# A two-layer routed network on one core: another order for the first layer's last four token tiles, its last routing group and the weight splits around them

## The chip, the cores and the metric

One Trainium2 chip, of which the program uses one core. The metric is the device time of one execution in microseconds (us). Runs of the same program agree within about 0.3%. A core has a matmul engine (PE, with its weight loads shown as PEld), a vector engine (DVE), an activation engine (ACT), a general engine (POOL, also called GpSimd) and a sequencer that issues transfers (SP). Each engine runs its own list of instructions strictly in the order in which they were written; they wait for each other through semaphores.

## The reference

The input is 2048 tokens of width 512 (4 batches of 512). Two layers run one after the other; each gates the tokens with a decaying two-way scan along the channels ("conditioning") and then adds a mixture of experts and a shared network.

```
# layer 0
h      = rmsnorm(sigmoid(x) * scan0(fside) * (0.8 + 0.2*tf))
logits = h @ router_w                    # 8 experts, the best 2 are taken
x      = x + sum_k p_k * expert_k(h) + shared(h)     # inner width 256
# layer 1
g      = sigmoid(x) * scan1(fside) * (0.8 + 0.2*tf)
logits = g @ gate_w.T                    # 32 experts, the best 6, 512 places each
x      = x + sum_k p_k * expert_k(g) + shared(g)     # inner width 352
```

`scanL` is, for each batch and channel, a sum with decay taken forward and backward over the positions, the numerator divided by the denominator. All products of the network are done as float16 pairs: a value is split into a high half and a low half, and three products (high by high, high by low, low by high) are added.

## The kernel before

The whole order of work is one generator, `stages()`, that yields pairs such as `("logit", 12)`. Every engine's program walks the same list and emits what it has for that name, so the generator alone sets the order on each of the five engines. There is no scheduler and no framework; the engines wait only through the semaphores written in the functions.

The tokens are 16 tiles of 128 (`f` = 0 to 15 in layer 0). The names that matter here, with the engine in brackets:

- A unit `u` of the scan is one of 32 pairs of a layer, a batch and 128 channels. `k_fwd` (DVE two scans, ACT two scalings by a gain), `k_bwd` (DVE two scans the other way), `k_den`, `k_num`, `k_rec`, `k_out` (DVE, POOL), `k_turn` (PE transposes, ACT copies out), `k_exp` (ACT), `k_load` (SP). Units 0 to 15 are layer 0's; 16 to 31 are layer 1's and run beside layer 0's experts.
- A tile: `f_tanh` (ACT), `gate` (DVE), `f_sq` (ACT square with a sum), `f_var` (DVE, then a power on POOL), `f_turn` (PE transposes, ACT copies out), `logit` (PE matmuls into one PSUM bank, DVE reads it), `f_hi` (ACT) and `f_lo` (DVE) for the two halves, `row` (SP stores the tile's rows), `x_turn` (SP, a transposing transfer).
- Routing of a group of four tiles: `r_top`, `r_red` (DVE), `r_pos` (PE), `r_copy` (DVE), `r_wts` (DVE); then `places0` (DVE: eight one-hot rows of 128 for a group), `r_count`, `table0` (PE and DVE: the list of rows of every block of an expert), `gather` (POOL, an indirect transfer of a block's rows).
- A block `n` of 128 rows: `gu_pe` (PE), `gu` (ACT tanh, two DVE products), `h_turn`, `h_low`, `down` (PE, with ACT copies out). Blocks 0 to 15 are the shared network of layer 0, 16 to 54 its experts'.
- A piece `k` of the weights: `w_load` (SP into one of two staging buffers), `w_hi` (ACT) and `w_lo` (DVE, or POOL for the pieces that are marked so). Layer 0 has 27 pieces; pieces 17 to 20 are loaded far ahead into spare room, all others go through the two staging buffers, so that a load waits for the split of the piece two before it.

Four waits matter. There is one PSUM bank for the logits, so each `logit` on PE waits until DVE has read the one before (`logits_free`). The first experts' block waits for the last split of layer 0's weights:

```
for k in last_pieces(n):
    eng.wait_ge(*low(k))
```

`gate` of tiles 12 to 15 waits for the scan's 16th unit (`eng.wait_ge(k_rt, k_ready(f))`), and `k_bwd` waits on DVE for ACT's gains of the same unit (`eng.wait_ge(k_gd, n + 1)`).

In the generator, `weights(n, upto)` stands for n times "load what may be loaded, `w_hi`, `w_lo`, load again"; `splits(n, low=False)` yields the `w_hi` alone and `low_half()` a `w_lo` that is outstanding.

Of the kernel before, what the change touches and what calls it, by code (L numbers as in the profile page):

```python
# [8 lines left out]
NT = T // P  # L9
# [25 lines left out]
R0, S1, R1, NBLK = 16, 55, 87, 215  # L35
# [80 lines left out]
def stages():  # L116
# [3 lines left out]
    def loads(n, upto):  # L120

        for _ in range(n):
            k = RING[done["load"]] if done["load"] < len(RING) else len(PIECES)
            if k < upto and done["load"] < sum(j < done["lo"] for j in RING) + 2:
                yield "w_load", k
                done["load"] += 1

    def splits(n, low=True):
        for _ in range(n):
            if done["hi"] in AHEAD or done["hi"] in RING[:done["load"]]:  # L130
                yield "w_hi", done["hi"]
                done["hi"] += 1
                if low:
                    yield from low_half()

    def low_half():
        if done["lo"] < done["hi"]:
            yield "w_lo", done["lo"]
            done["lo"] += 1

    def weights(n, upto):
        for _ in range(n):
            yield from loads(2, upto)
            yield from splits(1)
            yield from loads(2, upto)
# [11 lines left out]
    def second_half(u, piece=()):  # L157
        yield "k_den", u
        if u + 1 < 32:
            yield "k_min", u + 1  # L160
        yield "k_num", u
        if u + 1 < 32:
            yield "k_mul", u + 1
        yield from piece
        if u + 2 < 32:
            yield "k_load", u + 2
        yield "k_rec", u
# [4 lines left out]
    def turn_made():  # L172
        while made:
            u = made.pop()
            yield "k_turn", u
            if u in (19, 23):
                yield "k_store", u // 4

    def next_half():
        u, second = divmod(half[0], 2)  # L180
        if u >= 32:
            return
        half[0] += 1
        if second:
            yield from second_half(u)
            yield "k_out", u
            made.append(u)
        else:
            yield "k_fwd", u
            yield "k_bwd", u  # L190

    def after_half():

        u, second = divmod(half[0], 2)
        if second and raised[0] < u + 1 < 32:
            raised[0] = u + 1
            yield "k_exp", u + 1
# [77 lines left out]
    def split_row(i):  # L275
        yield "f_hi", i
        yield "f_lo", i
        yield "row", i
# [14 lines left out]
    yield "row", 9  # L293
    yield "x_turn", 9
    yield "x_load", 15
    for i in range(12, NT):
        yield "f_tanh", i
    yield from second_half(15, late_piece())
    yield "gu_pe", 8
    yield "k_out", 15  # L300
    yield "k_turn", 15
    yield "f_turn", 10
    yield "f_hi", 10
    yield "f_turn", 11
    yield "gu", 8
    yield "h_turn", 7
    yield "f_lo", 10
    yield "row", 10
    yield "x_turn", 10
    yield "gate", 12  # L310
    yield "gate", 13
    yield "logit", 10
    yield "gate", 14
    yield "gate", 15
    yield "logit", 11
    yield "f_turn", 12
    yield "f_sq", 12
    yield "f_turn", 13
    yield "f_sq", 13
    yield "down", 6  # L320
    yield "h_low", 7
    yield "f_sq", 14
    yield "f_sq", 15
    yield "r_top", 2
    yield "r_red", 2
    for i in range(12, NT):
        yield "f_var", i
    yield from weights(1, 27)
    yield "f_hi", 11
    yield "logit", 12  # L330
    yield "f_turn", 14
    yield "r_pos", 2
    yield "r_copy", 2
    yield "f_lo", 11
    yield "row", 11
    yield "x_turn", 11
    yield "logit", 13
    yield "f_turn", 15
    yield from weights(1, 27)
    yield "places0", 0  # L340
    yield "logit", 14
    yield from split_row(12)
    yield "x_turn", 12
    yield "places0", 1
    yield "logit", 15
    yield from weights(1, 27)
    yield "r_wts", 2
    yield "gu_pe", 9
    yield "r_top", 3
    yield "r_red", 3  # L350
    yield from split_row(13)
    yield "x_turn", 13
    yield from weights(2, 27)
    yield "r_pos", 3
    yield "r_copy", 3
    yield "gu", 9
# [1 line left out]
    yield "down", 7  # L358
    yield "h_low", 8
    yield "r_count", 0  # L360
    yield "places0", 2
    for i in (14, 15):
        yield from split_row(i)
    yield "r_wts", 3
    yield from weights(1, 27)
    yield "places0", 3
    yield "gu_pe", 10
    yield "x_turn", 14
    yield "table0", 0
    yield from weights(1, 27)  # L370
    yield "gu", 10
    yield "h_turn", 9
    yield "down", 8
    yield "h_low", 9
    for j in range(3):
        yield "gather", R0 + j
    yield from weights(1, 27)
    for n in range(11, R0):
        yield "gu_pe", n
        if n == 11:  # L380
            yield "x_turn", 15
        yield from turn_made()
        yield from next_half()
        yield "gu", n
        yield from after_half()
        yield "h_turn", n - 1
        yield "down", n - 2
        if n < R0 - 1:
            yield "h_low", n - 1
        yield from weights(1, 27)  # L390
    for n in (R0, R0 + 1):
        yield "x_turn", n
    for j in range(NB0 + 3):
# [165 lines left out]
def build(nc, xtok, fT, cst, svec, cond, rout, gatew, W0, W1, Y1):  # L559
    with ExitStack() as ctx:  # L560
# [287 lines left out]
        def _(eng):  # L848
# [111 lines left out]
            for what, n in stages():  # L960
                if what in mine:
                    mine[what](n)

        @block.gpsimd
        def _(eng):
# [91 lines left out]
            for what, n in stages():  # L1057
                if what in mine:
                    mine[what](n)

        @block.scalar
        def _(eng):
# [183 lines left out]
            for what, n in stages():  # L1246
                if what in mine:
                    mine[what](n)
# [656 lines left out]
```

## Time and profile before

| what | value |
|---|---|
| three runs | 1597.02, 1601.39, 1602.11 us (median 1601.39) |
| the profiled execution | 1600.68 us, of which the profile's span is 1598.8 us |
| busy share of the span | PE 84%, DVE 63%, ACT 46%, POOL 38% |
| mean granted PE clock | 0.944 of full speed |

The profiled execution is one more run of the same program; its span runs from the first instruction to the last one, and 1.9 us lie around it. Times in the rows below are microseconds from the start of the span. The change lies between about 208 and 320 us: before it come layer 0's scan units and most of its tiles, after it layer 0's expert blocks (316 to 514 us), and then layer 1.

### The profile page before, as it was taken

To read this page: it belongs to the slowest core of one execution; us is meant where nothing else is said; L and a number is where in the kernel's file an instruction comes from. 1 tells how busy PE (TensorE), PEld (TensorE's weight loads), DVE (VectorE), ACT (ScalarE), POOL (GpSimd) and SP (SyncE) were. 2 spreads that over 40 slices of the span, in tenths; PEclk is the share of its full clock that TensorE was granted. 3 is DMA by queue.
4 is the path that set the end of the run, shared out by engine and by line. 5 is a ranking of instruction groups with operands and counts; after the bars stand their busy time and mean duration, and the time that the engine had idled before them with its cause. 6 is when DMAs were issued, how large, how long until landed. Compare 5 with 4: busy or idle time off the path is not lost.

```text
span 1598.8 us, 23690 instructions
## 1 busy us (share of the span) xinstructions
PE 1345.1 (84%) x8220; PEld 811.5 (51%) x8220; DVE 1003.3 (63%) x1748; ACT 740.8 (46%) x1262; POOL 602.0 (38%) x466
## 2 busy tenths in 40 slices
PE   0146665599897499898898999999999999999997
PEld 0023342244443256565465666666666666666664
DVE  8999978989886558887635444444444444444222
ACT  4466653555455343343145444454444445444332
POOL 2344432543331442331023344444444444344443
PEclk9987766899999699998899999999999999999999
DMA  3557654687984867763049889899999988988665
GB/s 101 175 176 186 156 113 89 155 194 195 223 195 137 219 157 172 150 152 80 29 140 230 204 191 214 197 203 204 203 209 193 212 201 200 200 206 183 111 113 74
DMA packets 225234, 269.38 MB, mean 168 GB/s; under 512 B 149664, under 2 KB 149792, under 8 KB 224992
## 3 DMA queue, kind: packets, MB, share of 16 engines
q1 hardware_dynamic: 188464, 175.84, 43.5%
q0 software_dynamic: 36656, 92.03, 29.4%
q8 instruction: 70, 1.15, 0.3%
q14 instruction: 44, 0.36, 0.1%
HBM read 167.87 MB, written 70.32 MB: 149 GB/s over the span
## 4 chain that ended last, share of the span: by engine, by line
PE 59%; DVE 25%; issue 7%; ACT 4%; DMA 4%; POOL 1%; SPq 0%; POOLq 0%; ACTq 0%; DVEq 0%
PE psG L1788 33%; PE psO L1837 19%; DVE wkFD L1333 5%; PE psH L1805 3%; DMA ST<-W 2%; DVE wkFN L1308 2%; DVE wkFD L1304 2%; PE psX L1749 2%; DVE wkFD L1315 2%; DMA XSp<-XG 1%; DVE wkFN L1340 1%; DVE wkFD L1325 1%; DVE H L1613 1%; DVE XG L1377 1%; DVE Wlo L1594 1%
## 5 line engine op out<-in xcount | busy, mean ns | idle before, releaser
L1788 PE MATMUL psG<-Whi,XSp 128*128 128x352 f16 (+2 forms) x3000 | 673.2, 330 | 16.1 <-issue 9.7
L1788 PEld LDWEIGHTS psG<-Whi,XSp 128*128 128x128 f16 x3000 | 296.4, 100 | 217.9 <-issue 42.1
L1837 PE MATMUL psO<-Whi,HS 128*128 128x512 f16 (+1 forms) x1180 | 394.9, 387 | 0.0
L1788 PE MATMUL psG<-Wlo,XSp 128*128 128x352 f16 (+2 forms) x1500 | 389.9, 330 | 0.0
L1037 POOL DMA_INDIRECT out<-OB,posb x128 | 202.7, 1583 | 417.3 <-ACT OB L1241 408.4
L1594 DVE SCALAR_TENSOR_TENSOR Wlo<-ST,Whi 128x1088 f16<-128x1088 f32 (+1 forms) x117 | 150.9, 1291 | 225.5 <-ACT Whi L1187 217.6
L1613 DVE SCALAR_TENSOR_TENSOR H<-H,psG 128x352 f32<-128x352 f32 (+1 forms) x215 | 105.4, 490 | 240.8 <-ACT H L1206 214.0
L1837 PE MATMUL psO<-Wlo,HS 128*128 128x512 f16 (+1 forms) x590 | 228.7, 388 | 0.0
L1206 ACT ACTIVATE H<-psG 128x352 f32<-128x352 f32 (+1 forms) x215 | 95.3, 443 | 226.6 <-PE psG L1788 201.4
L1788 PEld LDWEIGHTS psG<-Wlo,XSp 128*128 128x128 f16 x1500 | 149.5, 100 | 94.1 <-issue 8.1
L1837 PEld LDWEIGHTS psO<-Whi,HS 128*128 128x128 f16 x1180 | 117.6, 100 | 120.0 <-issue 9.1
L1241 ACT ACTIVATE OB<-psO,WSL 128x512 f32<-128x512 f32 x128 | 88.1, 688 | 173.7 <-PE psO L1837 173.7
L1019 POOL DMA_INDIRECT XG<-xrows,posb x128 | 129.5, 1011 | 87.2 <-DVE posb L1525 38.7
L991 POOL TENSOR_TENSOR Wlo<-ST,Whi 128x1088 f16<-128x1088 f32 (+1 forms) x36 | 79.1, 2201 | 167.0 <-ACT Whi L1191 167.0
L1187 ACT ACTIVATE Whi<-ST 128x1088 f16<-128x1088 f32 (+1 forms) x117 | 128.5, 1099 | 20.8 <-DMA ST<-W 20.7
L1219 ACT CAST HS<-psH 128x384 f16<-128x384 f32 x160 | 75.7, 473 | 83.7 <-PE psH L1805 83.7
L1615 DVE SCALAR_TENSOR_TENSOR H<-H,psG 128x352 f32<-128x352 f32 (+1 forms) x215 | 106.4, 495 | 7.4
L979 POOL TENSOR_TENSOR wkFN<-wkFN,wkEU 128x512 f32<-128x512 f32 x32 | 40.5, 1266 | 187.2 <-DVE wkEK L1295 176.1
L1333 DVE RECIPROCAL wkFD<-wkFD 128x512 f32<-128x512 f32 x32 | 107.1, 3346 | 0.0
L1659 PE MATMUL psX<-C,wkFN 128*128 128x128 f32 x64 | 16.6, 411 | 101.5 <-DVE wkFN L1340 101.5
L1623 DVE TENSOR_TENSOR HS<-psH,HS 128x384 f16<-128x384 f32 x160 | 88.1, 550 | 15.5 <-ACT HS L1219 14.9
L1805 PE MATMUL psH<-C,H 128*128 128x128 f32 x480 | 79.3, 274 | 7.9 <-DVE H L1615 7.9
(220 smaller groups left out, 1535.7 us busy)
## 6 DMA issues: line engine op xcount, KB each, us to landing
ST<-W SPq DMA_DIRECT2D x134, 544.0 KB
ST<-W SPq DMA_DIRECT2D x23, 512.0 KB
slots<-OB SPq DMA_DIRECT2D x39, 256.0 KB
wkK<-fT SPq DMA_DIRECT2D x32, 256.0 KB
xrows<-XG SPq DMA_DIRECT2D x20, 256.0 KB, 4.4
y0rows<-x SPq DMA_DIRECT2D x8, 512.0 KB, 5.1
y0rows<-OB POOLq DMA_DIRECT2D x16, 256.0 KB, 4.3
out<-OB SPq DMA_DIRECT2D x16, 256.0 KB
```

The costliest lines, as they stand in the source:

```text
L1019: G.indirect_dma_start(out=XG[g % 3][:, 0:w], out_offset=None, in_=X[l][:, :], in_offset=bass.IndirectOffsetOnAxis(ap=idx[l][:, j:j + 1], ...
L1037: G.indirect_dma_start(out=Y1[:, :], out_offset=bass.IndirectOffsetOnAxis(ap=idx[1][:, j:j + 1], axis=0), in_=OB[o % 4][:, :], in_offset=N ...
L1187: op = A.activation(st if who == "pool" else hi, st, ACT.Copy, scale=WS)
L1206: A.activation(H32[a][:, 0:F], psG[a][0][:, 0:F], ACT.Tanh, scale=0.5 * UN).then_inc(b_tanh, 1)
L1241: A.activation(OB[o % 4][:, :], psO[bank(o)][:, :], ACT.Copy, scale=scale).then_inc(b_outa, 1)
L1333: V.reciprocal(FD[n % 2][:, :], FD[n % 2][:, :]).then_inc(k_rec, 1)
L1594: op = V.scalar_tensor_tensor(out=Wlo[:, at:at + cw], in0=st, scalar=WS, in1=Whi[:, at:at + cw], op0=ALU.mult, op1=ALU.subtract)
L1613: V.scalar_tensor_tensor(out=H, in0=H, scalar=1.0, in1=g, op0=ALU.add, op1=ALU.mult).then_inc(b_sil, 1)
L1615: V.scalar_tensor_tensor(out=H, in0=H, scalar=(-0.5, 0.5)[l] * XS * UN * UN, in1=u, op0=ALU.mult, op1=ALU.mult).then_inc(b_h, 1)
L1788: op = M.matmul(o, hx[:, x, q * P:q * P + P], w(half_, off + c, nn), start=first, stop=last)
L1805: op = M.transpose(bank_[:, q * P:q * P + P], H32[a][:, q * P:q * P + P], ident)
L1837: op = M.matmul(psO[bank(o)][:, :], hs(n)[:, x, q * P:q * P + P], columns[n](half_, off0 + q * 512, 512), start=(q == 0 and x == 0 and hal ...
```

## The change

Only `stages()` changes; the same instructions are emitted with the same waits, in another order. Lines behind the change move down by nine, so line 1130 before is line 1139 after.

```
-    for i in range(12, NT):
+    for i in range(12, 15):
         yield "f_tanh", i
...
     yield "k_out", 15
+    yield "gu", 8
+    yield "f_tanh", 15
     yield "k_turn", 15
...
-    yield "gate", 12
-    yield "gate", 13
-    yield "logit", 10
+    yield "f_sq", 12
+    yield "f_sq", 13
     yield "gate", 14
     yield "gate", 15
+    yield "logit", 10
     yield "logit", 11
     yield "f_turn", 12
-    yield "f_sq", 12
+    yield "f_sq", 14
     yield "f_turn", 13
-    yield "f_sq", 13
-    yield "down", 6
-    yield "h_low", 7
-    yield "f_sq", 14
     yield "f_sq", 15
...
+    yield "f_hi", 11
+    yield from weights(1, 27)
     yield "r_pos", 2
     yield "r_copy", 2
+    yield "logit", 13
+    yield "f_turn", 15
     yield "f_lo", 11
...
+    yield "r_wts", 2
...
+    yield "logit", 14
+    yield "places0", 0
+    yield "logit", 15
+    yield "down", 6
+    yield "h_low", 7
     yield from weights(1, 27)
-    yield "places0", 0
-    yield "logit", 14
-    yield from split_row(12)
-    yield "x_turn", 12
-    yield "places0", 1
-    yield "logit", 15
-    yield from weights(1, 27)
-    yield "r_wts", 2
-    yield "gu_pe", 9
     yield "r_top", 3
     yield "r_red", 3
...
+    yield "places0", 1
+    yield from split_row(14)
+    yield from weights(1, 27)
     yield "places0", 2
...
     yield "h_turn", 9
+    for j in range(3):
+        yield "gather", R0 + j
     yield "down", 8
     yield "h_low", 9
-    for j in range(3):
-        yield "gather", R0 + j
-    yield from weights(1, 27)
+    yield from weights(2, 27)
     for n in range(11, R0):
         yield "gu_pe", n
...
         yield from turn_made()
+        yield from splits(1, low=False)
         yield from next_half()
         yield "gu", n
         yield from after_half()
+        yield from low_half()
         yield "h_turn", n - 1
         yield "down", n - 2
...
-        yield from weights(1, 27)
+        yield from loads(2, 27)
+    yield from low_half()
```

Three places show what this does to an engine's list.

The first is ACT at tiles 12 to 15. In it `XG2,sm<-XR` are the squares (`f_sq`), `HT32<-psG01` and `OT<-psX` the copies of a turned tile (`f_turn`), `OB2<-psO0` and `HS<-psH` block 6's `down` and block 7's `h_low`, and `ex`, `et` the routing's exponentials. Before:

```order
L1154 COPY HT32<-psG01 128x512
L1130 ACTIVATE XG2,sm<-XR0 128x512
L1154 COPY OT<-psX 128x512
L1130 ACTIVATE XG2,sm<-XR1 128x512
L1235 ACTIVATE OB2<-psO0 128x512
L1224 ACTIVATE HS<-psH 128x256
L1130 ACTIVATE XG2,sm<-XR2 128x512
L1130 ACTIVATE XG2,sm<-XR3 128x512
L1160 ACTIVATE ex<-ex 128x4x8
L1162 ACTIVATE et<-et 128x4x2
```

After:

```order
L1139 ACTIVATE XG2,sm<-XR0 128x512
L1139 ACTIVATE XG2,sm<-XR1 128x512
L1163 COPY HT32<-psG01 128x512
L1139 ACTIVATE XG2,sm<-XR2 128x512
L1163 COPY OT<-psX 128x512
L1139 ACTIVATE XG2,sm<-XR3 128x512
L1169 ACTIVATE ex<-ex 128x4x8
L1171 ACTIVATE et<-et 128x4x2
```

Two squares stand ahead of the turned tiles' copies, and block 6's copy out stands no longer between the squares, but behind the two exponentials (further down).

The second is DVE between the positions of group 2 (`posb<-psG11`) and the logits of tile 14. `lg<-psG11` is the reading of a logit, `RT0<-XG1` and `RT1<-XR0` are low halves, `RT0<-iota16` the one-hot rows of `places0`, and `s1`, `et`, `s2`, `wk0` are `r_wts`. Before:

```order
L1469 COPY posb<-psG11 128x32
L1377 SCALAR_TENSOR_TENSOR RT0<-XG1,sm,RT0 128x512
L1387 TENSOR_SCALAR lg<-psG11,sm 128x8
L1535 TENSOR_TENSOR OT<-OH,posb 128x64
L1536 TENSOR_REDUCE gq<-OT 128x8
L1493 CAST gi<-gq 128x8
L1494 TENSOR_SCALAR gi<-gi 128x8
L1495 CAST gj<-gi 128x8
L1496 SCALAR_TENSOR_TENSOR qa<-gj,gq 128x8
L1543 TENSOR_SCALAR RT0<-iota16,qa,C 128x128 x8
L1387 TENSOR_SCALAR lg<-psG11,sm 128x8
```

After:

```order
L1478 COPY posb<-psG11 128x32
L1396 TENSOR_SCALAR lg<-psG11,sm 128x8
L1386 SCALAR_TENSOR_TENSOR RT0<-XG1,sm,RT0 128x512
L1457 TENSOR_REDUCE s1<-ex 128x4
L1458 RECIPROCAL s1<-s1 128x4
L1461 TENSOR_TENSOR et<-et,s1 128x4x2
L1462 TENSOR_REDUCE s2<-et 128x4
L1463 RECIPROCAL s2<-s2 128x4
L1464 TENSOR_TENSOR wk0<-et,s2 128x8
L1386 SCALAR_TENSOR_TENSOR RT1<-XR0,sm,RT1 128x512
L1396 TENSOR_SCALAR lg<-psG11,sm 128x8
```

The reading of tile 13's logits stands ahead of the low half, the group's one-hot rows no longer stand ahead of tile 14's reading, and `r_wts` has come up between the two readings.

The third is ACT where the second layer's scan starts. `Whi<-...` and `ST1<-...` are `w_hi` of the pieces 20 to 22, `wkFD0` and `wkFN0` the gains of unit 16. Before:

```order
L1235 ACTIVATE OB0<-psO0 128x512
L1224 ACTIVATE HS<-psH 128x256
L1185 ACTIVATE ST1<-ST1,rmsw 128x512 x2
L1191 CAST Whi<-ST1 128x1024
L1089 ACTIVATE wkFD0<-wkFD0,dcg 128x511
L1091 ACTIVATE wkFN0<-wkFN0,dcg 128x511
```

After:

```order
L1244 ACTIVATE OB0<-psO0 128x512
L1233 ACTIVATE HS<-psH 128x256
L1196 ACTIVATE Whi<-Wlo 128x1024
L1194 ACTIVATE ST1<-ST1,rmsw 128x512 x2
L1200 CAST Whi<-ST1 128x1024
L1194 ACTIVATE Whi<-ST0,rmsw 128x512 x2
L1098 ACTIVATE wkFD0<-wkFD0,dcg 128x511
L1100 ACTIVATE wkFN0<-wkFN0,dcg 128x511
```

Three pieces are split ahead of the gains where one was: piece 20 stood further up, and piece 22 stood behind block 9's `down`. In the loop over blocks 11 to 15 each `w_hi` has come up in the same way, from the end of its turn to ahead of the scan's gains; on DVE the `w_lo` keeps its place behind the block's `gu`.

## Rows read from the trace of the kernel before

**Rows 1.** Busy us (instructions) of PE, PEld, DVE, ACT, POOL; clock, DMA share, GB/s.

```profile
310.00:312.00 2.00, 0.00 (x0) 0.00 (x0) 2.00 (x3) 1.85 (x4) 0.00 (x0) 1.00 0.00 0
215.40:315.22 99.82, 58.78 (x300) 32.69 (x300) 79.60 (x194) 52.78 (x98) 34.24 (x29) 0.75 0.51 114
```

**Rows 2.** Chain of work that ended last, at the first experts' block: start, us, what.

```profile
314.00 1.24 DVE Wlo L1594
...
316.48 4.43 PE psG L1788 x12
```

**Rows 3.** DVE's waits from 215.4 to 315.3 us: total us, times, longest us.

```profile
DVE Wlo L1590 <- ACT Whi L1185: 5.0, 3, 2.5
DVE H L1613 <- ACT H L1206: 3.3, 1, 3.3
DVE sm L1369 <- ACT XG L1130: 2.9, 2, 2.3
DVE wkFD L1315 <- ACT wkFD L1089: 2.1, 1, 2.1
DVE RT L1377 <- ACT RT L1147: 1.5, 1, 1.5
DVE posb L1469 <- PE psG L1713: 0.8, 1, 0.8
...
DVE Wlo L1594 <- ACT Whi L1187: 0.8, 1, 0.8
```

**Rows 4.** DVE's timeline: start, duration, instruction, idle time before it and its end.

```profile
218.70 0.42 DVE L1613 SCALAR_TENSOR_TENSOR H<-H,psG 128x256 f32<-128x256 f32 x1 [3.33 <-ACT H L1206]
...
223.56 0.23 DVE L1387 TENSOR_SCALAR lg<-psG,sm 128x8 f32<-128x8 f32 x1 [0.79 <-PE psG L1690]
...
253.24 2.14 DVE L1590 SCALAR_TENSOR_TENSOR Wlo<-Wlo,rmsw,Whi 128x512 f16<-128x512 f32 x2 [2.51 <-ACT Whi L1185]
...
274.19 1.22 DVE L1304 TENSOR_TENSOR_SCAN wkFD<-dec,wkEK 128x512 f32<-128x512 f32 x1
```

**Rows 5.** ACT's timeline at unit 15's copy and ahead of unit 16's gains.

```profile
216.12 0.69 ACT L1108 ACTIVATE RT<-psX,cs 128x512 f32<-128x512 f32 x1 [1.30 <-PE psX L1659]
...
272.28 0.38 ACT L1216 ACTIVATE HS<-psH 128x256 f16<-128x256 f32 x1 [12.01 <-PE psH L1801]
...
275.60 1.33 ACT L1185 ACTIVATE ST<-ST,rmsw 128x512 f32<-128x512 f32 x2
...
277.91 0.72 ACT L1089 ACTIVATE wkFD<-wkFD,dcg 128x511 f32<-128x511 f32 x1
```

**Rows 6.** PE's timeline: tile 11's logits, and the matmuls of `table0`.

```profile
221.68 1.84 PE L1690 MATMUL psG<-rw,OT 128*128 128x8 f32 x8 [3.13 <-issue]
...
270.52 1.23 PE L1737 MATMUL psG<-RT 128*128 128x39 f16 x32 [10.66 <-DVE RT L1564]
```

**Rows 7.** POOL's and DVE's timelines: a split on POOL and the scan beside it.

```profile
289.73 2.31 POOL L991 TENSOR_TENSOR Wlo<-ST,Whi 128x1024 f16<-128x1024 f32 x1 [0.21 <-ACT Whi L1191]
...
290.75 2.37 DVE L1304 TENSOR_TENSOR_SCAN wkFD<-dec,wkEK 128x512 f32<-128x512 f32 x1
```

**Rows 8.** DVE's timeline: a low half, and the one-hot rows of groups 0 and 1.

```profile
233.10 2.10 DVE L1377 SCALAR_TENSOR_TENSOR RT<-XG,sm,RT 128x512 f16<-128x512 f32 x1 [1.51 <-ACT RT L1147]
...
236.58 3.81 DVE L1543 TENSOR_SCALAR RT<-iota,qa,C 128x128 f16<-128x128 f16 x8
...
242.43 1.87 DVE L1543 TENSOR_SCALAR RT<-iota,qa,C 128x128 f16<-128x128 f16 x8
```

**Rows 9.** Two splits on POOL that fall on the instructions of rows 8.

```profile
232.53 2.13 POOL L991 TENSOR_TENSOR Wlo<-ST,Whi 128x1024 f16<-128x1024 f32 x1 [0.71 <-ACT Whi L1191]
237.54 2.13 POOL L991 TENSOR_TENSOR Wlo<-ST,Whi 128x1024 f16<-128x1024 f32 x1 [2.89 <-ACT Whi L1191]
```

**Rows 10.** SP's issue of piece 23's load, and ACT's split that waits for it.

```profile
283.07 0.34 SPq L939 DMA_DIRECT2D ST<-W  x1
...
287.51 1.06 ACT L1187 ACTIVATE ST<-ST 128x1024 f32<-128x1024 f32 x1 [1.16 <-DMA ST<-W]
```

More of the change, by code:

```diff
@@ L304, in stages @@
     yield "f_turn", 11
-    yield "gu", 8
     yield "h_turn", 7
+    yield "gate", 12
+    yield "gate", 13
     yield "f_lo", 10
@@ L309, in stages @@
     yield "x_turn", 10
-    yield "gate", 12
-    yield "gate", 13
-    yield "logit", 10
+    yield "f_sq", 12
+    yield "f_sq", 13
     yield "gate", 14
     yield "gate", 15
+    yield "logit", 10
     yield "logit", 11
     yield "f_turn", 12
-    yield "f_sq", 12
+    yield "f_sq", 14
     yield "f_turn", 13
-    yield "f_sq", 13
-    yield "down", 6
-    yield "h_low", 7
-    yield "f_sq", 14
     yield "f_sq", 15
+    yield "f_var", 12
+    yield "f_var", 13
     yield "r_top", 2
     yield "r_red", 2
-    for i in range(12, NT):
-        yield "f_var", i
-    yield from weights(1, 27)
-    yield "f_hi", 11
+    yield "f_var", 14
+    yield "f_var", 15
     yield "logit", 12
     yield "f_turn", 14
+    yield "f_hi", 11
+    yield from weights(1, 27)
     yield "r_pos", 2
     yield "r_copy", 2
+    yield "logit", 13
+    yield "f_turn", 15
     yield "f_lo", 11
@@ L336, in stages @@
     yield "x_turn", 11
-    yield "logit", 13
-    yield "f_turn", 15
-    yield from weights(1, 27)
-    yield "places0", 0
-    yield "logit", 14
-    yield from split_row(12)
-    yield "x_turn", 12
-    yield "places0", 1
-    yield "logit", 15
-    yield from weights(1, 27)
-    yield "r_wts", 2
-    yield "gu_pe", 9
+    yield "r_wts", 2
+    yield "f_hi", 12
+    yield "f_hi", 13
+    yield "f_lo", 12
+    yield "row", 12
+    yield "x_turn", 12
+    yield "logit", 14
[3 more added lines that the diff above has]
+    yield "h_low", 7
+    yield from weights(1, 27)
     yield "r_top", 3
     yield "r_red", 3
-    yield from split_row(13)
+    yield "f_lo", 13
+    yield "row", 13
     yield "x_turn", 13
-    yield from weights(2, 27)
+    yield "gu_pe", 9
     yield "r_pos", 3
@@ L360, in stages @@
     yield "r_count", 0
+    yield "places0", 1
+    yield from split_row(14)
+    yield from weights(1, 27)
     yield "places0", 2
-    for i in (14, 15):
-        yield from split_row(i)
+    yield from weights(1, 27)
+    yield from split_row(15)
     yield "r_wts", 3
-    yield from weights(1, 27)
     yield "places0", 3
@@ L369, in stages @@
     yield "table0", 0
-    yield from weights(1, 27)
+    yield from weights(2, 27)
     yield "gu", 10
     yield "h_turn", 9
+    for j in range(3):
+        yield "gather", R0 + j
     yield "down", 8
     yield "h_low", 9
-    for j in range(3):
-        yield "gather", R0 + j
-    yield from weights(1, 27)
+    yield from weights(2, 27)
     for n in range(11, R0):
@@ L389, in stages @@
             yield "h_low", n - 1
-        yield from weights(1, 27)
+        yield from loads(2, 27)
+    yield from low_half()
     for n in (R0, R0 + 1):
```

## The prediction

> **What bounds the kernel now.** I read the shares by slice first: PE is the busiest engine, but the slices that the change touches are those in which PE has little to do. From 215.4 to 315.2 us PE works 59 of 100 us and DVE 80, at a mean granted clock of 0.75 [rows 1]. The chain of work that ended last says what closes this stretch: DVE's split of the last piece of layer 0's weights ends at 315.2, and the first experts' block starts on PE at 316.5 [rows 2]. Behind that point every engine has the same list before and after the change, and nothing there waits for a clock time, so what the stretch loses or gains should pass on to the end. The question is how long DVE takes from the end of unit 15's last product (218.70 less its wait of 3.33, so 215.4) to that split.
>
> DVE's 20 us without work in the stretch [rows 1] are mostly named by its waits: 17.2 us, of which 0.79 is one read of logits [rows 3, 4]. A second loss hides in busy time. A scan that takes 1.22 us in one place [rows 4] takes 2.37 in another, and ends 1.1 us after a split on POOL that started before it [rows 7]: it stood until POOL was done. The same is seen for a low half (ended at 235.2, POOL at 234.7) [rows 8, 9] and for eight one-hot rows: 3.81 against 1.87 us, with POOL's split from 237.54 to 239.67 between [rows 8, 9]. All of these have two inputs in SBUF or are 16-bit one-hot rows; I call them collisions. Before the change there are six in the stretch: twice 1.9 (one-hot rows of groups 0 and 2), twice 1.15 (scans of units 17 and 18), 1.4 (low half of tile 11) and 0.8 (the split at 253.2, 2.14 long [rows 4], of which the part beside POOL counts), 8.3 us together.
>
> **The change part by part.** No instruction is added or removed, and no transfer. So the sum is one over DVE's waits and collisions.
>
> *Block 8's tanh ahead.* DVE waits 3.33 us for it [rows 3, 4], since ACT does unit 15's copy and two tiles' work first. Now it is ready when DVE is; DVE does two products of 0.4 us (to 216.2) and then waits for unit 15's copy, which ends at 216.12 + 0.69 = 216.8 [rows 5]: 0.6 in place of 3.33, so -2.7. In the old order DVE needs 4.1 us from 218.70 to its next wait (223.56 - 0.79) [rows 4] for the same eight instructions, so it reads tile 10's logits at about 220.1, where before it read them at 221.4. PE's tile 11 can only start then and takes 1.84 us at the lower clock level [rows 6]: DVE waits 2.0 in place of 0.79, +1.2.
>
> *Squares ahead of block 6's copy out.* The wait of `f_var` for them, 2.9 us [rows 3], goes: the squares of tiles 14 and 15 are done while DVE does the routing of group 2. -2.9. What covers them is that routing; without it they would cost what they cost now.
>
> *Logits at once.* The position read of group 2 keeps a wait of 0.8 to 0.9 [rows 3], 0. The low half of tile 11 waits 1.5 now [rows 3]; in the new order DVE reads tile 13's logits first and waits one logit's round trip, 2.0 by the 1.84 above, and some 0.4 for tile 12's high half: +0.9. The further readings are covered by `r_wts`, low halves and the one-hot rows of group 0.
>
> *Splits behind.* Before, DVE waits 2.5 us at 253.2 for a split [rows 4] while group 3's positions lie ready. Now no split stands there; instead DVE may wait for block 9's matmuls, which PE does ahead of the positions. I put 1.4, between 0 (PE at the higher clock level) and 2.5 (the wait as it is): -1.1.
>
> *Piece 20 ahead of the scan.* Before, ACT is done with block 9's `h_low` 5.1 us after PE starts `table0` (270.52 to 275.60) [rows 5, 6], and DVE reaches its scan 3.7 us after that start [rows 4, 6]. Now piece 20 is split on ACT behind that `h_low`, about 1 us, and DVE needs it before the scan: 6.1 less 3.8, a new wait of 2.3. Between 0 and 3.5 (if ACT's copies come late by another piece). Queued behind it are both scans and the gains' users.
>
> *Gains.* DVE waits 2.1 for unit 16's gains [rows 3], which follow one piece of 2.3 us on ACT (275.60 to 277.91) [rows 5]. Now three pieces, 1.0 + 2.3 + 1.3 = 4.7 us, stand ahead, but DVE itself is later by the wait above, a split of 1.1 and its two scans: 0.8 is left, -1.3. In the loop over blocks 11 to 15 the waits for pieces 22, 24 and 26 (the other 2.5 of the 5.0, and 0.8 [rows 3]) go, since their high halves are made a scan earlier: -3.2; unit 17's gains now come 0.6 late behind piece 24: +0.6.
>
> These make -2.7 + 1.2 - 2.9 + 0.9 - 1.1 + 2.3 - 1.3 - 3.2 + 0.6 = -6.2 us.
>
> *Collisions.* POOL's splits keep their lengths (2.1 to 2.3 [rows 7, 9]) but meet other instructions. I place piece 17 on the two-input steps of group 2's places (1.7), 19 on group 3's weights (1.9), 23 and 25 on the last products of units 16 and 17 (1.4 each), 21 on a scan (0.3 net of the gains' wait), and 14 and 15 on the edge of something (0.5 each): 7.7 against 8.3, -0.6. That the small two-input steps of 8 columns stand still too is not shown by any row; I take it from the nearest ones, all of which do. The bounds: no collision at all, -8.3; seven whole splits, 7 x 2.2 = 15.4, +7.1.
>
> *At nothing:* the gathers ahead of `down` 8 (on POOL they wait for the table, which ends before that block's copy out), and the moved loads. Each load waits for the split two pieces back as before; the row store of tile 13 now stands on SP behind the load that waits for piece 15, and is not needed for 10 us more. If the cover is gone there, `table0` comes later by the same time. The transposes for block 16 are issued once unit 17's numerator is read and have landed by 310 (DMA share 0.00 from there [rows 1]), 5 us ahead of the release; they move with DVE.
>
> Sum: -6.2 - 0.6 = -6.8 us, on the profiled execution's 1600.68: 1593.9. That run lies 0.7 below the median shown, so a median may come at 1594.6. I say **1594**.
>
> **Rivals.** *The collisions miss* (chance 0.2). If the splits fall on products out of PSUM, reciprocals and small steps that don't stand still, up to 6 of the 7.7 us go: about 1588. For it: at 229 to 232 and 240 to 243 us I see DVE on such work. Against it: from unit 16 on POOL's splits follow its two products of the unit, which puts them on the last product again.
>
> *The collisions take the gain back* (0.17). All seven splits meet an instruction that stands until they end: -6.2 + 7.1, 1601.6, no change. It decides from 14 us of collisions on. The Trainium skill, page "SBUF — State Buffer", section "Who interferes with whom", says that a vector instruction with two SBUF inputs contends with a GpSimd instruction that reads SBUF, and that the one that comes second is blocked until the other ends. By that rule the small steps count too, whatever their size. The scan of rows 7 agrees: it ended 1.1 us after POOL.
>
> *The release moves to something else* (0.12), such as block 16's transposes or a late row store: 2 to 5 us of the gain are left, 1596 to 1599; the 5 us of slack above speak against it.
>
> *A late weight load stalls ACT* (0.08), slower. Four high halves (23 to 26) now stand on ACT ahead of a tanh or of the gains. Piece 23 landed 4.4 us after its issue [rows 10]; by my places each has about 3 us more before DVE feels it. From 9 us per load on, 4 x 1.7 us eat the gain; at 11 us, 4 x 3.7 - 6.8 = +8, 1609. Against it: the transfers were quiet in the stretch (mean DMA share 0.51 [rows 1]).
>
> **How the numbers follow.** The forecast holds 0.43 with 1590 to 1598 as its own range. A measurement here tells about 0.3%, 4.8 us, from no change. Of the forecast some 0.35 lies beyond 4.8 us and 0.08 within; with the rivals, faster is 0.35 + 0.2 + 0.05 of the moved release, and I round to 0.65; same 0.27; slower 0.08. The range 1587 to 1601 leaves out the slow rival and the ends of the others.
>
> **What would show it.** In the changed profile: DVE's wait for the tanh at unit 15's end shrinks to a wait of `gate` on ACT's copy; no `f_var` wait; tile 15's logits read near 236 (now 244); group 3's positions near 241 (now 255); a new wait of DVE's split on ACT ahead of unit 16's scan; no waits for splits in the loop; the last split ending near 308 and PE's first experts' block near 310. If DVE waits for ACT in the loop, or ACT for weights, the sum is wrong there; if the block starts early and the end does not move, the last step is.

## The result: 0.3 to 0.4% faster, and the profile after

| kernel | median us (runs) | ratio to before, 95% interval |
|---|---|---|
| before | 1599.93 (16) | 1 |
| changed | 1593.08 (16) | 0.9958 [0.9944, 0.9971] |
| changed, second series (before there 1600.52) | 1596.09 (12) | 0.9969 [0.9954, 0.9984] |

By the ratios, which rest on all runs of a row, the two series give 6.7 and 5.0 us less (the medians differ by 6.9 and 4.4). The profiled execution of the changed kernel took 1597.61 us (its span 1595.7) and is the longest of the first 16. Lines of the changed kernel lie nine below those of before.

The stretch of [rows 1] in the trace of after, in the same columns, now ends at 310.1, and the chain has the same two steps as in [rows 2], 4.65 us earlier at the block:

```profile
215.40:310.10 94.70, 57.52 (x300) 34.24 (x300) 78.95 (x194) 52.35 (x98) 33.33 (x29) 0.74 0.54 120
```

```profile
308.87 1.23 DVE Wlo L1603
310.10 1.73 issue
311.83 4.75 PE psG L1797 x12
```

DVE has 78.95 us of busy time for 79.60, in a stretch 5.1 us shorter and at nearly the same clock (0.74 for 0.75): what went is mostly waiting. DVE's waits from 215.4 to 310.1 us (total us, times, longest us) now are:

```profile
DVE lg L1396 <- PE psG L1699: 4.0, 2, 2.0
DVE posb L1478 <- PE psG L1722: 2.9, 2, 1.9
DVE wkFD L1324 <- ACT wkFD L1098: 2.9, 3, 2.2
DVE Wlo L1603 <- ACT Whi L1196: 2.2, 1, 2.2
DVE XR L1360 <- ACT RT L1117: 0.8, 1, 0.8
```

Together they are 12.8 us in place of 17.2 [rows 3, 4]. The waits for block 8's tanh, for the squares and for a high half in the loop are gone; those for logits and positions grew, and the low half of piece 20 has a wait of its own. On DVE's timeline, in order: tile 15's logits, group 3's positions, the low half of piece 20, and unit 16's first scan the other way.

```profile
236.52 0.22 DVE L1396 TENSOR_SCALAR lg<-psG,sm 128x8 f32<-128x8 f32 x1
...
242.51 0.19 DVE L1478 COPY posb<-psG 128x32 f32<-128x32 f32 x1 [1.86 <-PE psG L1722]
...
270.15 1.23 DVE L1603 SCALAR_TENSOR_TENSOR Wlo<-Wlo,Whi 128x1024 f16<-128x1024 f32 x1 [2.18 <-ACT Whi L1196]
...
275.79 1.41 DVE L1324 TENSOR_TENSOR_SCAN wkFD<-dec,wkFD 128x511 f32<-128x511 f32 x1 [2.16 <-ACT wkFD L1098]
```

The last of these waits was to shrink to 0.8. ACT's timeline shows why it did not: with piece 20 done, ACT stands 1.38 us at piece 21, and what it waits for is DVE's low half of piece 20.

```profile
269.06 1.06 ACT L1196 ACTIVATE Whi<-Wlo 128x1024 f16<-128x1024 f32 x1
271.50 1.33 ACT L1194 ACTIVATE ST<-ST,rmsw 128x512 f32<-128x512 f32 x2 [1.38 <-DVE Wlo L1603]
```

The collisions stayed, at other instructions. These are DVE's long steps, and POOL's splits beside them:

```profile
230.41 1.67 DVE L1461 TENSOR_TENSOR et<-et,s 128x8 f32<-128x8 f32 x1
...
249.01 2.02 DVE L1502 CAST gi<-gq 128x8 int32<-128x8 f32 x1
...
251.69 3.77 DVE L1552 TENSOR_SCALAR RT<-iota,qa,C 128x128 f16<-128x128 f16 x8
...
285.49 1.95 DVE L1349 SCALAR_TENSOR_TENSOR wkFN<-wkFD,wkFN 128x512 f32<-128x512 f32 x1
```

```profile
229.91 2.14 POOL L1000 TENSOR_TENSOR Wlo<-ST,Whi 128x1024 f16<-128x1024 f32 x1 [3.06 <-ACT Whi L1200]
...
248.89 2.12 POOL L1000 TENSOR_TENSOR Wlo<-Whi 128x1024 f16<-128x1024 f32 x1 [3.04 <-ACT Whi L1200]
...
253.02 2.16 POOL L1000 TENSOR_TENSOR Wlo<-Whi 128x1024 f16<-128x1024 f32 x1 [2.02 <-ACT Whi L1200]
...
284.77 2.12 POOL L1000 TENSOR_TENSOR Wlo<-ST,Whi 128x1024 f16<-128x1024 f32 x1
```

Each of the four ends 0 to 0.6 us after the split beside it. Without one, the same steps take 0.17, 0.17, 1.87 and 0.69 us (at 256.46, 257.66, 258.48 and, for unit 18, 315.12). With unit 17's last product (1.93) that is 1.5 + 1.85 + 1.9 + 1.25 + 1.25 = 7.75 us.

### The profile page after: what moved, and what is told of

The parts are those of the page before. It is cut to its first block, busy times and chain, and to the rows that moved or that the text cites. A ratio compares the mean times of both kernels' runs of the same rounds, so it can differ in the third digit from the quotient of the medians.

```text
span 1595.7 us, 23690 instructions
## 1 busy us (share of the span) xinstructions
PE 1342.5 (84%) x8220; PEld 813.3 (51%) x8220; DVE 1002.2 (63%) x1748; ACT 740.9 (46%) x1262; POOL 604.9 (38%) x466
## 3 DMA queue, kind: packets, MB, share of 16 engines
q8 instruction: 70, 1.15, 0.3%
## 4 chain that ended last, share of the span: by engine, by line
PE 60%; DVE 24%; issue 7%; DMA 4%; ACT 3%; POOL 0%; SPq 0%; POOLq 0%; ACTq 0%; DVEq 0%
PE psG L1797 33%; PE psO L1846 19%; DVE wkFD L1342 5%; PE psH L1814 3%; DVE wkFD L1324 2%; DMA ST<-W 2%; DMA XSp<-XG 2%; PE psX L1758 2%; DVE wkFN L1317 2%; DVE wkFD L1313 1%; DVE wkFN L1349 1%; DVE wkFN L1327 1%; DVE XG L1386 1%; DVE H L1622 1%; DVE wkFD L1334 1%
```

## Experiments

Block 16's start is read from each profile; that of before is 316.48, that of the changed kernel 311.83. Each start is that of one profile: the second profile of before lies 1.95 us off the first, that of the changed kernel 0.09. The ratio is to the kernel before, on the same chip. Where a kernel was timed once, for its profile, the time stands without a ratio: single times of one kernel differ by up to 10 us here and decide nothing.

| run | edit against | block 16 | time |
|---|---|---|---|
| before_again | none | 318.43 | 0.9990 [0.9976, 1.0003] |
| late_release | changed | 316.75 | 0.9992 [0.9977, 1.0007] |
| loop_part | before | 315.98 | 0.9978 [0.9962, 0.9994] |
| after_again | changed, none | 311.74 | 0.9969 [0.9954, 0.9984] |
| early14 | changed | 311.18 | once, 1593.90 us |
| dve_17_19 | changed | 309.84 | once, 1591.61 us |
| piece20 | changed | 309.79 | 0.9946 [0.9934, 0.9958] |
| gu_first | changed | 309.76 | once, 1587.07 us |
| first_part | before | 309.46 | 0.9955 [0.9939, 0.9972] |
| gu_turn | changed | 309.29 | once, 1585.85 us |
| best | changed | 307.28 | 0.9934 [0.9911, 0.9957] |
| best2 | changed | 306.06 | 0.9915 [0.9897, 0.9933] |

### Both kernels once more, and a later release

**after_again** (no edit).

> The changed kernel once more, for a second profile. Theory A (the stretch up to the last split of layer 0's weights is a sum of DVE's waits and collisions, and the lead at block 16 passes on): block 16 starts again within 0.3 us of 311.8, and the time is 4 to 9 us below the kernel before; how much of the lead is left at the end of the span differs from one execution to the next, because single transposing transfers of 9 us behind block 16 come at other places. Rival B (part of the lead is taken back for good behind block 16, as the first pair of profiles has it: 4.65 us at block 16, 2.7 at the end): the same transfers at 347 and 392 us are long again, and the time is about 3 us below before.

Block 16 came at 311.74, and the time was 5.0 us [2.6, 7.4] below before. The chain of the first profile of after holds two transfers that make PE wait:

```profile
347.34 8.77 DMA XSp<-XG
391.64 9.03 DMA XSp<-XG
```

In the second profile the chain between 340 and 440 us has no transfer. Matched to the profile of before by the same instruction on DVE, the first profile of after leads by 4.3 us at 340, by 1.2 at 420 to 440, 5.8 at 600, 4.1 at 700 and 2.7 from 880 to the end; the second by 4.3, 3.7, 5.7, 4.0 and 5.5 (4.7 at the very end). So the 2 us missing at the end of the first pair are not lost for good: theory A.

**before_again** (no edit).

> The kernel before against itself, for a second profile of it. Block 16 starts again within 1 us of 316.5 and the ratio holds 1. Theory A: what lies behind block 16 differs from the first profile of before by 1 to 6 us, since single transposing transfers fall otherwise; the first profile lost 1.4 to 2 us near 430 that four other kernels' profiles did not lose. Rival B: 430 to 530 is slow in every execution of before, and a part of the gain of the other kernels (1.5 to 3 us) lies there and not in the stretch.

The ratio holds 1, but block 16 came 1.95 us later than in the first profile, so the first part of the expectation missed. Where in [rows 7] a scan stands 1.15 us, POOL's split here starts 0.04 us ahead of unit 16's last product, and that product stands for the whole split (POOL's timeline, then DVE's):

```profile
289.37 2.35 POOL L991 TENSOR_TENSOR Wlo<-ST,Whi 128x1024 f16<-128x1024 f32 x1
```

```profile
289.41 2.88 DVE L1340 SCALAR_TENSOR_TENSOR wkFN<-wkFD,wkFN 128x512 f32<-128x512 f32 x1
...
306.20 2.84 DVE L1340 SCALAR_TENSOR_TENSOR wkFN<-wkFD,wkFN 128x512 f32<-128x512 f32 x1
```

That is 2.2 us twice in place of 1.15 twice. A split that starts 0.36 us earlier than at 289.73 costs 1 us more. So the kernel before varies by 2 us in this stretch from one execution to the next, and the profile that the sum was made against shows its better case. Rival B falls: behind block 16 this execution makes up 3.1 us on the first profile between 400 and 530, so what the first lost there is not lost in every execution.

**late_release**: the changed kernel with

```diff
-        yield from low_half()
+        if n < R0 - 1:
+            yield from low_half()
...
             yield from next_half()
+        if j == 0:
+            yield from low_half()
```

> The changed kernel with the last split (piece 26) moved on DVE behind unit 18's products, reciprocal and last product: it ends 5.8 us later (0.68 + 0.69 + 0.42 + 3.35 + 0.69 us), near 315.9, and block 16 starts near 317.6. Nothing else is added. Theory A (the release passes on whole): 5 to 6 us slower than the changed kernel, about the time of before. Rival B (what follows block 16 is set by the transposes, and a lead or delay there is mostly swallowed): less than 3 us slower than the changed kernel.

The split ended at 315.1 and block 16 started at 316.75, 4.9 us after the changed kernel's (5.8 was expected):

```profile
314.00 1.15 DVE Wlo L1605
315.14 1.60 issue
316.75 5.30 PE psG L1799 x12
```

The ratio lies 0.0034 above the first series of the changed kernel and 0.0023 above the second: 5.4 and 3.7 us. The time is that of before. That speaks for A, above the rival's 3 us, though the intervals with the second series still touch.

### The two parts of the change

**first_part**: the changed order up to `places0` 3; behind it the old one, which also puts piece 20 back:

```diff
     yield "table0", 0
-    yield from weights(2, 27)
+    yield from weights(3, 27)
     yield "gu", 10
...
     for n in range(11, R0):
...
-        yield from splits(1, low=False)
         yield from next_half()
...
-        yield from loads(2, 27)
+        yield from weights(1, 27)
```

> Only the order up to the routing of group 3 is the changed one; piece 20 is split where it was before the change (ahead of block 10's products), gathers and loop are those of before. Theory A: the terms of that part with what the trace of after measures, waits -2.6 + 1.2 - 2.9 + 0.7 - 0.6 = -4.2 us and collisions 5.25 for 6.0, give -5.0 at the one-hot table; from there as before: the time is 5 us below before, block 16 near 311.5. If so, the rest of the change is worth nothing here. Rival B: 2 to 3 us below.

It gave more than the expected 5.0: 7.2 us less [4.5, 9.8], block 16 at 309.46. On DVE unit 16's first scan starts at 267.62, against 274.19 [rows 4] and 271.30 in the changed kernel:

```profile
221.38 0.23 DVE L1393 TENSOR_SCALAR lg<-psG,sm 128x8 f32<-128x8 f32 x1 [1.17 <-PE psG L1696]
...
267.62 1.22 DVE L1310 TENSOR_TENSOR_SCAN wkFD<-dec,wkEK 128x512 f32<-128x512 f32 x1
...
270.24 1.28 DVE L1321 TENSOR_TENSOR_SCAN wkFD<-dec,wkFD 128x511 f32<-128x511 f32 x1 [0.29 <-ACT wkFD L1095]
```

Of the 3.7 us by which this scan leads the changed kernel's, 2.2 are the missing wait for piece 20, and 0.7 is a shorter wait for group 3's positions (1.14 for 1.86). Another 0.8 is PE's clock: tile 11's logits took 1.03 us here and 1.83 in the first profile of after, the same matmuls in the same order (here, then after):

```profile
220.31 1.03 PE L1696 MATMUL psG<-rw,OT 128*128 128x8 f32 x8 [1.76 <-issue]
```

```profile
220.28 1.83 PE L1699 MATMUL psG<-rw,OT 128*128 128x8 f32 x8 [1.76 <-issue]
```

Over these matmuls the granted clock was 1.00 here (2.4 GHz) and 0.51 in after (about the lower level, 1.2 GHz); PE had worked about 0.5 of the 2.2 us ahead of them in both. DVE waited 1.17 for 1.97. In the second profile of after it also waited 1.17, at a clock of 1.00, so this part of the lead belongs to the execution and not to the kernel. The first part alone brings the whole of the gain.

**loop_part**: the old order up to `places0` 3, the changed one behind it, with piece 20 and 21 where they were.

> Only the rest: gathers ahead of block 8's down, high halves a scan earlier and low halves behind the products in the loop over blocks 11 to 15; the order up to group 3's routing is that of before. Theory A: three waits for splits, 3.3 us, go; unit 16's gains come one high half, 1.3, later, those of units 17 and 18 0.3 and 0.45: -1.2 us, block 16 near 315.2, the time 1 us below before, which a measurement can't tell from nothing. Rival (as predicted, the loop is worth -2.6): block 16 near 313.9.

Block 16 at 315.98: 0.5 us. The waits for splits in the loop are gone, but unit 16's gains are late and the scan behind them meets POOL:

```profile
279.75 1.89 DVE L1318 TENSOR_TENSOR_SCAN wkFD<-dec,wkFD 128x511 f32<-128x511 f32 x1 [3.37 <-ACT wkFD L1092]
```

The wait for the gains is 3.37 us for 2.13 [rows 3]. Of the 3.2 us of waits for splits that go, 1.5 come back at the gains of units 16 and 17, 0.8 as longer steps beside POOL, and 0.7 between the end of the split and block 16's first matmul. So against this profile of before the predicted -2.6 for the loop does not come out as a term of its own. It is not ruled out on average: against the second profile of before block 16 comes 2.45 us earlier, and the time, 3.5 us less [1.0, 6.1], agrees with either.

**piece20**: the changed kernel with

```diff
     yield "table0", 0
-    yield from weights(2, 27)
+    yield from weights(3, 27)
     yield "gu", 10
...
     yield "h_low", 9
-    yield from weights(2, 27)
+    yield from weights(1, 27)
```

> The changed kernel with piece 20 split where it was before the change, behind piece 18 and ahead of block 10's products; the rest of the changed order stays. Theory A (piece 20's new place costs twice: DVE waits 2.2 us for its high half, and ACT then waits 1.4 us for its low half before piece 21, which makes unit 16's gains late): the wait of 2.18 us goes, ACT goes from block 9's low half straight on to pieces 21 and 22, unit 16's gains wait shrinks from 2.2 to about 1.5; block 16 starts near 308.8 and the time is 9 to 11 us below before, 2 to 4 below the changed kernel. Rival (the high halves of 21 and 22 ahead of the gains are what makes them late, wherever piece 20 stands): DVE's wait moves whole to the gains, 4 us, and block 16 stays at 311.8.

On DVE the low half has no wait, and the gains' wait is 1.63 for 2.16; ACT goes from block 9's low half (268.59) straight to piece 21:

```profile
267.26 1.22 DVE L1603 SCALAR_TENSOR_TENSOR Wlo<-Wlo,Whi 128x1024 f16<-128x1024 f32 x1
...
273.14 2.31 DVE L1324 TENSOR_TENSOR_SCAN wkFD<-dec,wkFD 128x511 f32<-128x511 f32 x1 [1.63 <-ACT wkFD L1098]
```

```profile
268.85 1.33 ACT L1194 ACTIVATE ST<-ST,rmsw 128x512 f32<-128x512 f32 x2
```

The rival fell: DVE's wait did not move to the gains. Block 16 started 2.0 us earlier than in the changed kernel (expected 3.0; the scan's collision with piece 21, 1.05 us, took the rest), and the time is 8.6 us [6.7, 10.6] below before. That piece 20's new place is what the changed kernel loses is shown by the wait that went, less surely by the time.

### The collisions

**early14**: the changed kernel with

```diff
     yield "f_sq", 13
+    yield from weights(1, 27)
     yield "gate", 14
...
     yield "f_hi", 11
-    yield from weights(1, 27)
     yield "r_pos", 2
```

> The changed kernel with piece 14 split on ACT and POOL ahead of the last two gatings (ACT idles there for 3 us) in place of behind tile 11's high half. Theory A (the step of eight columns with two inputs that took 1.67 us beside POOL's split stood until it ended): it takes 0.17 us, the same split falls on the search for the largest logits, which has one input and keeps its 0.17 us a step, and tile 15's logits are read 1.5 us earlier, near 235.0. Rival (the step is long for another reason, such as its place behind a reciprocal): 1.67 us again.

POOL's split of piece 14 now runs from 222.68 to 224.81. DVE's rows beside it, and the step that had taken 1.67 us:

```profile
222.95 0.17 DVE L1403 MAX8 mx<-lg 128x8 f32<-128x8 f32 x1
223.15 0.09 DVE L1404 MATCH_VALUE_LOAD ix<-mx,lg 128x8 f32 x1
223.23 0.16 DVE L1404 FIND_INDEX8 ix<-mx,lg 128x8 uint32<-128x8 f32 x1
...
230.93 0.17 DVE L1461 TENSOR_TENSOR et<-et,s 128x8 f32<-128x8 f32 x1
```

0.17 us, as theory A has it, and the search is not slowed at all. Tile 15's logits are read at 235.81, 13.1 us behind the read of tile 11's (222.69); in the changed kernel it was 14.4 (222.16 to 236.52). Of the 1.5 us freed, 0.2 became a wait for a high half; the clock time near 235.0 missed because the stretch itself began 0.5 us later.

**dve_17_19**: the changed kernel with

```diff
-"pool" if 3 <= len(out) < 15 or len(out) % 2 else "dve"
+"pool" if 3 <= len(out) < 15 or len(out) in (15, 21, 23, 25) or len(out) == 1 else "dve"
```

> The changed kernel with pieces 17 and 19 given to DVE in place of POOL, so that POOL has no split between 245 and 270 us. Theory A (the conversion to integers, with one input, and the one-hot rows stand because of POOL's splits): they take 0.17 and 1.87 us in place of 2.02 and 3.77, 3.75 us less, while DVE has two splits of 1.2 and 1.4 more: unit 16's scan 1.1 us earlier against the same kernel's start of the stretch, and ACT saves its second pass over the two pieces. Rival (DVE's longer steps there have another cause, such as ACT's copies beside them): both steps stay long and the stretch is 2.6 us longer.

The one-hot rows of group 2 took 1.87 us, and unit 16's scan started at 269.56, 46.2 us behind the read of tile 11's logits against 49.1 in the changed kernel (and 48.6 in its second profile): 2.4 to 2.9 us less, more than the 1.1 expected. ACT's shorter work also took 1.3 us off the wait for piece 20:

```profile
250.66 1.87 DVE L1552 TENSOR_SCALAR RT<-iota,qa,C 128x128 f16<-128x128 f16 x8
...
268.41 1.23 DVE L1603 SCALAR_TENSOR_TENSOR Wlo<-Wlo,Whi 128x1024 f16<-128x1024 f32 x1 [0.90 <-ACT Whi L1196]
```

So a split given to POOL cost DVE more (1.85 and 1.9) than making it itself (1.2 and 1.4).

**gu_first**: the changed kernel with, in the loop over blocks 11 to 15,

```diff
-        yield from next_half()
-        yield "gu", n
+        yield from next_half("gu", n)
...
             yield from second_half(u)
+            if ahead:
+                yield ahead
             yield "k_out", u
```

> The changed kernel with the two products of a block ahead of the unit's last product in the loop over blocks 11 to 15 (they read PSUM). Theory A (the last product of units 16 and 17 stands until POOL's split ends): POOL's split lies beside the products of the block, which keep their 0.42 us, and the last product takes about 1.1 in place of 1.95 and 1.93: 1.7 us less in all, block 16 near 310.2. Rival (DVE stands for the whole of POOL's split wherever it comes second): the products of the block stand in its place and nothing is gained.

Neither theory held whole. The block's products kept 0.36 and 0.42 us, and the last products took 1.41 and 1.38 for 1.95 and 1.93. But units 17 and 18 now waited 1.05 and 0.77 us for their gains (0.27 and 0.45 in the changed kernel): of the 1.1 us won, 1.1 came back. That block 16 starts at 309.76, near the expected 310.2, is not the edit's doing: unit 16's second scan, which stands ahead of what was edited, starts 1.6 us earlier than in the changed kernel (274.18 for 275.79), and from there to block 16 it takes 35.6 us for 36.0.

```profile
284.43 1.41 DVE L1352 SCALAR_TENSOR_TENSOR wkFN<-wkFD,wkFN 128x512 f32<-128x512 f32 x1
...
289.13 1.28 DVE L1327 TENSOR_TENSOR_SCAN wkFD<-dec,wkFD 128x511 f32<-128x511 f32 x1 [1.05 <-ACT wkFD L1101]
```

**gu_turn**: that, and

```diff
-        yield from turn_made()
         yield from splits(1, low=False)
+        yield from turn_made()
```

> As gu_first, with the high half of the loop's next piece also ahead of the copy of the unit's transposes on ACT, in place of behind it. Theory A (what gu_first gave back went into unit 17's and 18's gains, 1.05 and 0.77 us, because on ACT a high half of 1.3 stood between that copy and the gains while ACT idled 3 to 5 us ahead of the copy): both waits go to 0.2 or less, the last products keep 1.4 us, and from unit 16's second scan to block 16's start it is 1.6 to 1.8 us less than in gu_first (there 35.6 us, from 274.18 to 309.76). Rival (the gains wait for the transposes on PE or for DVE's own scans): the waits stay.

Both waits went, as theory A has it, and from unit 16's second scan to block 16 it is 33.6 us (275.67 to 309.29) against 35.6 in gu_first and 36.0 in the changed kernel:

```profile
285.92 1.40 DVE L1352 SCALAR_TENSOR_TENSOR wkFN<-wkFD,wkFN 128x512 f32<-128x512 f32 x1
...
289.49 1.25 DVE L1327 TENSOR_TENSOR_SCAN wkFD<-dec,wkFD 128x511 f32<-128x511 f32 x1
```

### What the runs point to, together

**best**: the edits of piece20, early14, gu_first and gu_turn, with pieces 17, 19 and 21 on DVE (21's low half behind block 11's products).

> What the runs so far point to, together: piece 20 at its old place, piece 14 early, pieces 17, 19 and 21 on DVE, a block's products ahead of a unit's last product and the high halves ahead of the transposes' copy in the loop. Theory A: against the kernel with piece 20 alone, -1.3 (piece 14), -1.1 (17 and 19), -0.7 (21: the scan's collision of 1.0 and 1.0 of the gains' wait go, a split of 1.3 comes), -1.8 (loop): block 16 near 305 and the time about 1587, 13 to 14 us below before. Rival (behind a start of about 308 block 16 waits for something else, its transposes or the gathers): block 16 stays at 308 to 309 and the time at 1590.

Block 16 started at 307.28, and the time is 10.6 us [6.9, 14.2] below before. Of the 2.3 us short of 305, 2.06 are one wait. ACT stood 5.2 us for the load of piece 23, and the next run shows that unit 17's gains are late because of it (ACT's timeline, then DVE's):

```profile
278.04 1.06 ACT L1201 ACTIVATE ST<-ST 128x1024 f32<-128x1024 f32 x1 [5.20 <-DMA ST<-W]
...
285.90 0.69 ACT L1122 ACTIVATE RT<-psG,cs 128x512 f32<-128x512 f32 x1 [3.20 <-PE psG L1673]
```

```profile
287.23 1.28 DVE L1329 TENSOR_TENSOR_SCAN wkFD<-dec,wkFD 128x511 f32<-128x511 f32 x1 [2.06 <-ACT wkFD L1103]
```

**best2**: best with, for blocks 12 and 14,

```diff
-        yield from splits(1, low=False)
+        if n % 2:
+            yield from splits(1, low=False)
...
             yield "h_low", n - 1
+        if n % 2 == 0:
+            yield from splits(1)
```

> As best, with the high halves of pieces 23 and 25 behind the work of blocks 12 and 14 on ACT, in place of ahead of it. Theory A (in best, ACT stood 5.2 us at piece 23 for its weight load, block 12's tanh behind it came late, PE's next block and unit 16's transposes with it, and unit 17's gains 2.06 us late on DVE): that wait goes to 0.3 or less, block 16 starts 1.8 us earlier than in best, near 305.5, and the time is 1 to 3 us below best, which the measurement can't tell from nothing. Rival (unit 16's transposes are late on PE for another reason): the wait of 2.06 us stays and block 16 starts near 307.3 again.

The wait went to nothing and block 16 started at 306.06. It won 1.2 and not 1.8 us against best, since unit 16's last product now meets the whole of piece 23's split (2.59 us). At 1586.69 us, 0.9915 [0.9897, 0.9933], this version is faster than before, and than both series of the changed kernel (0.9958 and 0.9969, intervals apart). It still has collisions: that product, and a scan of unit 18 beside piece 25's split (3.15 us for 1.22).

## Why the prediction was right, and where it was not

The forecast was 1594 us, 6.8 below the profiled execution, and the two series gave 6.7 and 5.0 less. The mechanism is the one that was named: the end of DVE's split releases block 16, and on average the release passes on about one to one. From before (316.5 and 318.4, ratio 1) to best2 (306.06) the block moved by 11.4 us from the mean of the two and the time by 13.6; in late_release 4.9 us of delay cost 3.7 to 5.4. By terms, from DVE's waits in the first profile of each:

| term, us | predicted | measured |
|---|---|---|
| block 8's tanh ahead | -2.7 | -2.6 (0.75 for 3.33) |
| tile 11's logits | +1.2 | +1.2 (1.97 for 0.79) |
| squares ahead | -2.9 | -2.9 |
| logits at once | +0.9 | +0.8 (1.06 and 2.03 for 0.79 and 1.51) |
| splits behind | -1.1 | -0.6 (1.86 for 2.51) |
| piece 20 ahead of the scan | +2.3 | +2.2 |
| gains of unit 16 | -1.3 | 0 (2.16 for 2.13) |
| splits in the loop | -3.2 | -3.2 |
| later gains | +0.6 | +0.7 (0.27 and 0.45) |
| collisions | -0.6 (7.7 us) | -0.5 (7.75 us) |
| sum | -6.8 | -4.9 |

The split ended 5.1 us earlier and the block started 4.65 earlier: 310.1 and 311.8 where the text said 308 and 310. Tile 15's logits were read at 236.5 (near 236 was said) and group 3's positions at 242.5 (near 241): piece 14's collision and the longer wait for the positions had come by then, and the gains came behind.

**The step that failed is the gains of unit 16.** The working let three pieces follow each other on ACT, 4.7 us, and gave DVE the delay of a wait, a split and two scans against it. It left out that ACT's piece 21 waits for the low half of piece 20 (`if k == 21: ... eng.wait_ge(*low(j))` in the high half's function), which the change had just put on DVE behind a wait of its own. So the two engines stand for each other in turn: DVE 2.18 us for ACT, ACT 1.38 for DVE, DVE 2.16 for ACT. Without ACT's 1.38 us the last wait would be 0.78, by this sum the predicted 0.8. piece20 takes the first two waits away and the third shrinks to 1.63; best, with piece 21's copy in one pass, has 0.28 left. The wait for the positions (1.86 for a guessed 1.4) lay within its bounds; it was 1.1 in first_part and 1.7 in after_again.

**The collisions** came out at the predicted sum by other places: piece 14 cost 1.5 and not 0.5, piece 15 nothing, and piece 17 fell on the places' steps as predicted, but on one of them with a single input. That small steps stand still too, taken from larger neighbours, is now shown (1.67 and 0.17 us, early14). The Trainium skill, page "SBUF — State Buffer", section "Who interferes with whom", says that a vector instruction with two SBUF inputs contends with a GpSimd instruction that reads SBUF: the trace agrees with 1.67 us for eight columns. The same section counts conversions among the instructions that can take the shared ports with one input; the conversion at 249.01, 2.02 us, agrees.

**That the number came closer than its terms** is in part luck. The measured terms add up to -4.9 us and block 16 moved by 4.65, where 6.8 was forecast; two things outside the working lie between that and the time. The profile of before that it starts from shows the cheaper case of two collisions; in the second one block 16 comes 1.95 us later, so between the means of two profiles of each kernel the block moved by 5.7. And behind block 16 single executions lose or make up 2 to 3 us, which the two series average differently: the changed kernel's first profile has the two long transfers in its chain, and what before_again makes up there has no cause shown. The +1.2 for tile 11's logits held in the first profile alone; in the second DVE waited 1.17 for 0.79.

**The rivals.** Collisions neither missed nor took the gain back. The release did not move to another engine: it followed DVE's split down to 306 (the second series' 1596.09 us alone would not exclude that rival, which said 1596 to 1599; the chain does). A late weight load did not bind in the changed kernel (ACT waited 1.27 us for piece 23 and DVE did not feel it), but it is what bound in best, at 5.2 us: the mechanism was real, the margin smaller than thought. The gathers ahead of block 8's down, costed at nothing, were not tried alone.

**Open:** from the end of the split to block 16's first matmul it takes 1.22 to 1.25 us in before, before_again and first_part, and 1.6 to 1.9 in the eleven profiles with the changed loop. No row between names a cause.

## What to carry to other kernels

Before moving a step ahead on one engine, list the waits of whatever then stands behind it on the other engine: a piece that waits for another piece's second half turns one wait into three. A stretch on which one engine sets the end is worth a sum over its waits and over the instructions that stand beside another engine's work, and both should be read from more than one profile, since a phase of 0.4 us can move 2 us. Work handed to a helper engine is not free when it stops the engine it was meant to relieve: here DVE is better off making two of the splits itself.

## What the runs showed of the hardware

- DVE instructions of 0.17 us stood up to 1.85 us beside a POOL subtraction of 2.1: one of eight columns with two inputs, and a conversion from f32 to int32 with one. MAX8, its match and its index search (0.09 to 0.17 us; the rows of the last two name two tiles) and the products that read PSUM (0.36 to 0.42) were not slowed beside the same subtraction.
- Which instruction pays depends on who comes first: POOL's split 0.04 us ahead of unit 16's last product made it take 2.88 us; 0.37 us behind its start, the product took 0.69 and a later scan 2.37 [rows 7].
- The same eight logit matmuls took 1.83 us in one execution of the changed kernel and 1.03 in another, at a granted clock of 0.51 and of 1.00; DVE's wait moved from 1.97 to 1.17 with them.
- Transposing transfers of gathered rows held PE for 8.8 and 9.0 us in one execution of the changed kernel, and for none in another.
